# Moving a branch on a mask flag ahead of the first score step, with the two operations that feed the flag

**Profiler page.** One profiled execution on the slowest core, in us unless ns is written; L12 is line 12 of the kernel. 1 busy time (PEld: TensorE's weight loads), 2 busy tenths in 40 slices (PEclk: granted clock), 3 DMA queues, 4 the chain that ended last, 5 costly groups with the idle time before them and its releaser, 6 DMA issues. The chain is left out here.

```text
span 541.3 us, 11677 instructions
## 1 busy us (share of the span) xinstructions
PE 467.3 (86%) x4202; PEld 391.4 (72%) x4202; DVE 336.0 (62%) x687; ACT 291.9 (54%) x534; POOL 128.8 (24%) x250
## 2 busy tenths in 40 slices
PE   0854839999999999997777669799999999999996
PEld 0643637878778786874565467589999899999985
DVE  5973927687797968677838745454463535545442
ACT  2551335665575766667548627456455455555451
POOL 4331523234342415232102100110230303113010
PEclk9966978999999999996598879999999999999999
DMA  8979997998979897998930000001010100101011
GB/s 298 283 196 180 279 184 229 193 246 198 205 221 178 255 181 198 207 238 261 196 85 2 4 3 1 1 0 40 0 39 0 39 10 29 39 0 39 0 39 40
DMA packets 31831, 65.43 MB, mean 121 GB/s; under 512 B 5186, under 2 KB 23362, under 8 KB 28482
## 3 DMA queue, kind: packets, MB, share of 16 engines
q1 hardware_dynamic: 30068, 64.57, 48.0%
q10 hardware_dynamic: 1728, 0.39, 0.5%
HBM read 47.00 MB, written 17.56 MB: 119 GB/s over the span
## 5 line engine op out<-in xcount | busy, mean ns | idle before, releaser
L800 DVE TENSOR_REDUCE neg_max<-psum 128x4 f32<-128x512 f32 x128 | 82.0, 682 | 31.3 <-PE psum L993 31.1
L1259 DVE TENSOR_TENSOR attend_mem<-odd_stack_mem,attend_mem 128x512 fp32r<-128x512 f32 x64 | 49.3, 771 | 82.3 <-ACT attend_mem L1245 82.3
L1305 PEld LDWEIGHTS psum<-attend_mem,attend_mem 128*128 128x128 f32 x768 | 98.0, 191 | 3.3
L1305 PE MATMUL psum<-attend_mem,attend_mem 128*128 128x256 f32 x768 | 100.2, 283 | 0.0
L1293 PE MATMUL psum<-project_mem,value_mem 128*128 128x512 f32 x384 | 96.3, 392 | 1.4 <-PEq L465 1.4
L1244 ACT ACTIVATE odd_stack_mem<-psum,hid_bias 128x512 f32<-128x512 f32 x64 | 44.2, 690 | 86.7 <-PE psum L1293 85.2
L648 ACT ACTIVATE exps<-psum 128x512 f32<-128x512 f32 x128 | 68.9, 592 | 25.7 <-PE psum L993 18.5
L1293 PEld LDWEIGHTS psum<-project_mem,value_mem 128*128 128x128 f32 x384 | 69.0, 189 | 13.8 <-issue 1.6
L993 PE MATMUL psum<-attend_mem,attend_mem 102*128 102x128 bf16 (+1 forms) x512 | 46.4, 232 | 15.4 <-issue 9.0
L1225 POOL TENSOR_TENSOR odd_stack_mem<-x_all,bias_sum 128x1024 f32<-128x1024 f32 x8 | 19.2, 2399 | 153.4 <-DMA out_x<-odd_stack_mem 134.6
L993 PEld LDWEIGHTS psum<-attend_mem,attend_mem 102*128 102x128 bf16 (+1 forms) x512 | 34.0, 103 | 27.1 <-issue 19.8
(11 more groups left out here) (102 smaller groups left out, 747.3 us busy)
## 6 DMA issues: line engine op xcount, KB each, us to landing
part_scr<-project_mem SPq DMA_DIRECT2D x32, 384.0 KB, 4.6
attend_mem<-part_scr SPq DMA_DIRECT2D x16, 384.0 KB
odd_stack_mem<-part_scr SPq DMA_DIRECT2D x16, 384.0 KB
x_all<-in_x SPq DMA_DIRECT2D x8, 512.0 KB, 9.7
project_mem<-in_ctx_t SPq DMA_DIRECT2D x8, 512.0 KB, 10.0
value_mem<-in_masks SPq DMA_DIRECT2D x8, 512.0 KB, 9.4
attend_mem<-part_scr SPq DMA_DIRECT2D x16, 256.0 KB
odd_stack_mem<-part_scr SPq DMA_DIRECT2D x16, 256.0 KB
```

Source lines behind the costliest of these rows:

```text
L800: nc.vector.tensor_reduce(neg_max[:, n, b, 4 * q:4 * q + 4], SLOT[slot][:, q, :].rearrange("p (h n) -> p h n", n=P), AX_X, ALU.max, negate ...
L1259: nc.vector.tensor_tensor(gl[:, buf], gf[:, buf], gh[:, buf].bitcast(F32), ALU.subtract)\
L1305: last = nc.tensor.matmul(Y[b // 2][:, (b % 2) * DM:(b % 2 + 1) * DM], t[:, c % HID_BUFS, tok], w[:, c, :], start=(c == 0 and i == 0 and b ...
```

**Old kernel.**

- time, median of 3 (lowest to highest): 542.45 us (542.32 to 544.74)
- the profiled execution: time, span: 543.06 us, 541.3 us
- TensorE (PE) matmuls, busy: 467.3 us (86%)
- VectorE (DVE) busy: 336.0 us (62%)
- ScalarE (ACT) busy: 291.9 us (54%)
- GpSimd (POOL) busy: 128.8 us (24%)
- granted TensorE clock, mean over the span: 0.935 of full
- DMA, over the span: 121 GB/s

**Reference program.**

```python
scores = einsum('bhqd,bhkd->bhqk', Q, K) * scale      # 16 heads of 16
scores = scores - slopes * (query_pos - key_pos)
scores = where(mask == 0, -inf, scores)               # mask: 32 x 128 x 128 integers
e = exp(scores - max(scores)); attn = e / (1 + sum(e))
x = x + (attn @ V) @ W_o.T
x = x + ffn(layernorm(x))
```

**Patch.** TensorE waits for the flag and branches ahead of step 0, so step 0 too is in both copies and in the copy without masks has no mask products. ScalarE's square of the masks goes from the start of step -1 to step -2, behind the split of the first context. VectorE's minimum goes from behind the context split of step -1 to the middle of that step, behind the second rest of the first group's keys, and so ahead of the split of the tokens for group 1's query projection.

```diff
--- before.py
+++ after.py
@@ -320,9 +320,9 @@
             for j in range(FIRST_STEP, 0):
                 step(None, *groups(j))
 
-        def pipeline(eng, step, begin=0):
-
-            for j in range(begin, LOOP_STEP):
+        def pipeline(eng, step):
+
+            for j in range(0, LOOP_STEP):
                 step(None, *groups(j))
             with eng.Fori(0, LOOP_TURNS) as turn:
                 step(None, *groups(LOOP_STEP, turn))
@@ -714,9 +714,6 @@
                     nc.scalar.activation(w_high_part[w][:], wa[:, w], ACT.Copy).then_inc(w_high, 1)
 
                 def step(butterfly, maxima, attend, project, value):
-                    if project and project.start == 1:
-                        act.wait_ge(all_masks_in, 16)
-                        nc.scalar.activation(mask_squares, all_masks, ACT.Square).then_inc(squares_done, 1)
                     for i in range(2 * GB):
                         if attend:
                             exp(attend, i)
@@ -774,6 +771,9 @@
                         act.wait_ge(ctx_in, 16 * (project.n + 1))
                         for c in range(2):
                             nc.scalar.activation(ch[:, c], ctx_raw[:, c], ACT.Copy).then_inc(ctx_high, 1)
+                    if project and project.start == 0:
+                        act.wait_ge(all_masks_in, 16)
+                        nc.scalar.activation(mask_squares, all_masks, ACT.Square).then_inc(squares_done, 1)
                     if butterfly == "down mixes":
                         take_blocks(2)
                         take_blocks(3)
@@ -883,6 +883,10 @@
                             norm_apply(dve, project.n, project.n)
                         if value and i in (1, 2):
                             make_rest(value, i + 1)
+                        if project and project.start == 1 and i == 2:
+
+                            dve.wait_ge(squares_done, 1)
+                            nc.vector.tensor_reduce(row_least[:], mask_squares, AX_X, ALU.min).then_inc(least_found, 1)
                         if attend and i >= 3 and i % 2:
                             normalise(attend, (i - 3) // 2)
                         if project and maxima and i < 2:
@@ -939,10 +943,6 @@
                             .then_inc(ctx_split[1], 1)
                         if project.start == 0:
                             split_positions()
-                        if project.start == 1:
-
-                            dve.wait_ge(squares_done, 1)
-                            nc.vector.tensor_reduce(row_least[:], mask_squares, AX_X, ALU.min).then_inc(least_found, 1)
                     if butterfly == "up mixes":
                         for k in range(1, BLOCK_STAGES):
                             grow_blocks(1, k)
@@ -1196,14 +1196,13 @@
                 pe.wait_ge(rows_found, 1)
                 nc.tensor.matmul(TURN[:, 0:GB], row_masked[:, 0:1].to_broadcast([P, P]), neg_half[:, :],
                                  start=True, stop=True).then_inc(masked_full, 1)
-                step(True, None, *groups(0))
                 pe.wait_ge(masked_ready, 1)
                 any_masked = pe.value_load(masked[0:1, 0:1], min_val=0, max_val=P)
 
                 with pe.If(any_masked > 0):
-                    pipeline(pe, partial(step, True), 1)
+                    pipeline(pe, partial(step, True))
                 with pe.Else():
-                    pipeline(pe, partial(step, False), 1)
+                    pipeline(pe, partial(step, False))
 
 
         HB = [psum[:, i, :] for i in (2, 3, 6, 7)]
```

**Effect.** The changed kernel is slower: 549.01 us against 542.75 us (medians of 4 runs each). The profiled execution took 548.64 us with a span of 546.9 us, 5.6 us more than the 541.3 us of before. TensorE was busy 466.5 us where it was 467.3, so it has no more to do; it waits longer.

The account below looks back on a forecast made before the run. TensorE was taken to bound the kernel from step 1 on, ahead of it stacks arriving by DMA and the branch. 0.3 + 3 - 1 gave about 2 us gain: 540.5 us, range 536.0 to 544.0.

Parts of the forecast that it names:

- Some 5.8 of the 8.12 us behind step 0 are exposed, and some 3 us of clock: Behind step 0: TensorE's gap, read as flag load and jump, would go, saving 5.8 us and about 3 us of clock.
- The branch again takes 8 us; about 5.5 us are exposed ahead of step 0: Ahead of step 0: an 8 us branch starts it at about 53 us, stacks landing at 47.80; about 5.5 us exposed.
- The wait for group 1's stacks costs 1 us: Start of step 1: TensorE waits for group 1's stacks, whose keys are projected later; 1 us taken off the gain.
- The prediction's strongest way to the other side: Step 0's delay of about 5 us reaches the stack loads, the full DMA cannot catch up; kernel ends at about 545 us.
- The moved minimum makes the flag some 2 us later: Opening: the 4.41 us minimum precedes the token split; query projection ends about 3.2 us later, flag at about 45.2, not 43.21.
- The square's move is free: ScalarE's moved square of the masks was held to cost nothing, since the rests after it wait for VectorE.
- The 16 mask products of step 0: Step 0 on TensorE: the change takes these products away; no separate size was given.

**Why the prediction was wrong.**

The main cause of the loss is the taken jump to the far copy of TensorE's program, put where nothing as long runs beside it. The jump lasted 9.86 us, and with the flag's load ahead of it held TensorE until 11.04 us after the flag; step 0 started 8.59 us later, group 1's keys were projected and stored late, the DMA ran nearly dry for a while (share 0.32 from 61 to 70 us, before 0.89), and the stacks came 4.8 us late. The branch moved alone costs no less than the whole change (549.19 us against 543.75, ratio 1.0137, 1.0084 to 1.0191); the whole change with the two copies exchanged, so that no jump is taken there, costs nothing that could be measured (544.13 us against 543.57, 1.0007, 0.9987 to 1.0028).

- **"Some 5.8 of the 8.12 us behind step 0 are exposed, and some 3 us of clock": the step that failed.** The forecast took most of this standstill of TensorE for time that a branch elsewhere would save, since VectorE's results were there at about 73.3 us. But step 1 also reads group 1's stacks. In the kernel before with the two copies exchanged, TensorE passes the branch without a jump, starts step 1 at 72.50 us, and then waits 5.54 us for these stacks, until 79.24 us; the time is that of before (543.78 us against 543.57, 1.0003, 0.9977 to 1.0029). With no branch anywhere it is that of before too (542.91 us against 543.75). So the gap there was worth nothing that could be measured. The clock was not kept up either: after the wait it is 0.64 from 79 to 85 us, where it was 0.52 before, and in the changed kernel it is 0.53 from 84.7 to 91 us.
- **"The branch again takes 8 us; about 5.5 us are exposed ahead of step 0": right in kind, too small.** It took 11.04 us from the flag, and step 0 started 8.59 us later than before, 0.8 us of which the opening was late anyway. The forecast read the price off the gap of 8.12 us; the branch itself had lasted 10.32 us there, its start hidden under matmuls still running.
- **"The wait for group 1's stacks costs 1 us": too small, and in the place that decides.** The wait alone is 1.73 us, but the first product from these stacks is 4.81 us later and the span 5.6 us longer; the rest of the kernel behind that product takes about the same time in every run (460.0 to 463.2 us in eight). The prediction's strongest way to the other side told this chain, step 0's delay passing through the keys' parts into the stack loads, and gave it 545 us, still short of the 549.01 us measured. One part of it did not hold: the DMA was not full all the way, it ran nearly dry, and the store of the keys' parts landed sooner than before.
- **"The moved minimum makes the flag some 2 us later": right, and harmless.** Flag at 45.35 us, forecast 45.2. With the moves alone the kernel took 543.93 us against 543.75 (1.0005, 0.9978 to 1.0032), since step 0 waits for its stacks until 48.24 us anyway.
- **"The square's move is free": right**, by the same run, in which both operations are moved.
- **The 16 mask products of step 0** were named as saved, but have no term in the sum. Leaving them out gives back most of 2.2 us on the way to the keys' store, but without any branch the kernel still took 542.91 us against 543.75 (0.9999, 0.9972 to 1.0025): TensorE then waits longer for the stacks.

What makes the jump so long can be read from the traces for the most part. Loading the flag took 0.49 us and costs nothing visible (543.00 us with the load against 542.91 without), and the branch not taken lasted 0.09 us. In the taken jump of the changed kernel no packet of the instruction queue moves for the first 7.0 of the 9.86 us, then one of 16 KB takes 1.28 us. In the run with the copies exchanged, where the branch at this place is not taken, none moves from 45 to 55 us. The Trainium skill, page "Runtime: NRT & Kernel Launch", section "Instruction fetch mechanics", says that code is prefetched in sequence only, and that a taken branch to a target outside the loaded pages has to fetch it by DMA before going on. The traces agree: the gap of 11.24 us comes with the jump and its packet and goes with them.

How much the full DMA adds shows in the jump that the exchange brings to the end of the near copy. With the DMA all but idle (share 0.02) it lasted 3.42 us, in the kernel before with the copies exchanged 3.41 us, and its packet moved 1.0 us after the start; in the four kernels that jump with the DMA full (share 1.01 to 1.04) the jump lasted 9.86 to 10.92 us and the packet came 7.0 to 7.9 us after the start. So some 6 to 7 us are the wait for the fetch to begin. These jumps go to different places, and no run made one and the same jump under both loads, so this size is an estimate.

**What to carry to other kernels.**

A gap with no releaser says only that an engine stood still; look for the row of the branch itself, which here had begun 2.74 us ahead of the gap, under matmuls still running. And before the gap's length is counted as gain, look what else the next work needs and when that arrives, for a second wait may end at the same time. Ask at the new place of a branch what hides it, and let the copy that usually runs follow the branch directly: here that alone took away a jump of 9.86 us, for one of 3.42 us at the end of the copy, mostly under matmuls. When transfers feed the next step, follow a delay through the store and the load that depend on it, since a DMA that runs dry does not give the time back.

**What was not expected of the hardware.**

One taken jump in TensorE's program lasted 9.86 us, and the same branch not taken 0.09 us. The jump was as long behind step 0 as ahead of it: 10.32 us before and 9.86 us after, at about the same full DMA (share 1.04 and 1.03); only the gaps that it left differ, 8.12 and 11.24 us. With the DMA all but idle a jump over the other copy lasted 3.42 us. And a taken jump need not fetch: the hardware loop's jump back to its start lasted 0.24 us in the kernel before (at 139.76 us, DMA share 0.94 from 139 to 141 us), and no instruction packet moved from 140 to 200 us, in the loop's second turn.
